# First layer of a four-layer graph network: where TensorE issues the second product of the next step

### What does this kernel compute?

```python
def ssp(x):
    return jax.nn.softplus(x) - LOG2
f = ssp(edge_feats @ We1 + be1)          # first product
f = ssp(f @ We2 + be2)                   # second product
h = node_feats @ Wn + bn
msg = h[src] * f                         # gather and message
agg = jax.ops.segment_sum(msg, dst, num_segments=node_feats.shape[0])
out = ssp(agg @ Wc + bc)
return out @ Wo + bo
```

### Which lines change?

In the first layer's steps with sorting, the call `second_product(at(1))` moves from the head of the step to behind the window sum. `first_product` now stands at the head. Nothing else differs, and every wait and every product stays as it was.

```diff
                 def body(at):
                     g, u, phase = at(0), at.unit(), at.t % SLOTS
-                    second_product(at(1))
                     first_product(at(3), at(4))
                     if g:
                         rows_ready(0, g)
                         pe.wait_ge(s_oh, g.n + 1)
                         pe.wait_ge(s_added, g.n + 3)
                         sum_window(0, g, g.slot, ps_agg[g.odd]).then_inc(s_agg, 1)
+                    second_product(at(1))
                     if u and at.t >= 0:
                         if phase == 0:
                             count_before(u)
```

### Where does the old version spend its time?

The page is one execution under the profiler, slowest core; times in us unless marked ns, Lnnn a source line. Parts: engine busy times, 40 slices in busy tenths (PEclk is TensorE's granted clock), DMA queues, the critical chain, the costliest instruction groups (busy, mean ns, idle before and its releaser), DMA issues.

```text
span 8111.3 us, 123380 instructions
## 1 busy us (share of the span) xinstructions
PE 5545.5 (68%) x28784; PEld 4200.2 (52%) x28802; DVE 4223.8 (52%) x14855; ACT 2567.1 (32%) x8147; POOL 5780.9 (71%) x4759
## 2 busy tenths in 40 slices
PE   3777787777784777884677789666665655566555
PEld 3555555555553544432544447555555555555554
DVE  7677777776655444557444556333333333333333
ACT  1444444444435665544222223111111111111111
POOL 3777777777745777752777770788888888888882
PEclk9888888888865788875778895555555555555555
DMA  1322222222212222221332220333333333333333
GB/s 49 113 49 50 50 49 50 49 49 47 47 22 61 63 62 62 60 47 51 64 64 63 62 55 27 23 22 22 22 22 22 22 22 22 22 22 22 22 22 86
DMA packets 524637, 357.60 MB, mean 44 GB/s; under 512 B 344934, under 2 KB 442376, under 8 KB 524042
## 3 DMA queue, kind: packets, MB, share of 16 engines
q0 software_dynamic: 326208, 154.97, 20.3%
q1 hardware_dynamic: 195886, 198.49, 7.6%
q10 hardware_dynamic: 2198, 0.27, 0.0%
HBM read 269.30 MB, written 84.07 MB: 44 GB/s over the span
## 4 chain that ended last, share of the span: by engine, by line
DMA 30%; PE 25%; POOL 21%; issue 14%; DVE 7%; ACT 2%; DVEq 1%; SPq 0%; POOLq 0%; ACTq 0%
DMA acc<-aggT,to_idx 15%; POOL acc L826 13%; DMA gath<-table,idx 12%; POOL gath L766 8%; PE ps L1910 7%; PE ps L1946 3%; PE ps L1881 2%; PE ps L1984 2%; PE ps L1896 2%; PE ps L1999 1%; PE ps L2002 1%; DMA table<-work 1%; PE ps L1864 1%; DVE hT L1379 1%; DMA aggT<-acc 1%
## 5 line engine op out<-in xcount | busy, mean ns | idle before, releaser
L766 POOL DMA_INDIRECT gath<-table,idx x3156 | 3269.2, 1036 | 1187.2 <-issue 1096.2
L826 POOL DMA_INDIRECT acc<-aggT,to_idx x1564 | 2417.5, 1546 | 694.3 <-issue 476.0
L2159 PE MATMUL ps<-ident,aggT 128*128 128x128 f32 x1564 | 415.3, 419 | 1144.2 <-DVE aggT L1751 1144.2
L1122 ACT ACTIVATE aggT<-ps 128x512 f32<-128x512 f32 x391 | 233.5, 597 | 2541.7 <-PE ps L2183 2541.7
L1780 DVE TENSOR_TENSOR to_idx<-later,aggT 128x4 int32<-128x4 f32 x391 | 63.6, 163 | 1703.1 <-DMA acc<-aggT,to_idx 1703.0
L2159 PEld LDWEIGHTS ps<-ident,aggT 128*128 128x128 f32 x1564 | 273.0, 213 | 1240.8 <-issue 1240.8
L1910 PE MATMUL ps<-onehot,gath 128*64 128x128 f32 x3184 | 547.5, 328 | 510.0 <-DMA gath<-table,idx 509.3
L2183 PE MATMUL ps<-aggT,onehot 128*128 128x128 f32 x3128 | 773.2, 427 | 3.4 <-DVE aggT L1765 3.0
L1559 DVE TENSOR_SCALAR work<-iota_w,hT 128x32 bf16<-128x32 f16 (+11 forms) x2400 | 580.8, 302 | 315.4 <-PE ps L2002 312.1
L1910 PEld LDWEIGHTS ps<-onehot,gath 128*64 128x64 f32 x3184 | 441.2, 166 | 569.1 <-DMA gath<-table,idx 565.8
L2166 PEld LDWEIGHTS ps<-aggT 128*128 128x128 f32 x3128 | 709.7, 331 | 5.4 <-issue 4.3
(11 more groups left out here) (287 smaller groups left out, 9390.2 us busy)
## 6 DMA issues: line engine op xcount, KB each, us to landing
hT<-cell_rows SPq DMA_DIRECT2D x240, 312.5 KB
gath<-table,idx POOLq DMA_INDIRECT x3156
hT<-in_edge_attr SPq DMA_DIRECT2D x390, 128.0 KB
acc<-aggT,to_idx POOLq DMA_INDIRECT x1564, 3.2
acc<-zeros SPq DMA_DIRECT2D x104, 125.0 KB
aggT<-table SPq DMA_DIRECT2D x391, 32.0 KB, 1.8
table<-work SPq DMA_DIRECT2D x100, 125.0 KB
aggT<-acc SPq DMA_DIRECT2D x100, 125.0 KB
```

The lines of the kernel that those rows point to most:

```text
L766: nc.gpsimd.indirect_dma_start(out=gath[g.slot][:, j * D:(j + 1) * D], out_offset=None, in_=table[L][:, :], in_offset=bass.IndirectOffsetO ...
L826: nc.gpsimd.indirect_dma_start(out=acc[j][:, :], out_offset=bass.IndirectOffsetOnAxis(ap=to_idx[g.slot][:, j:j + 1], axis=0), in_=total[g. ...
L2159: ins = T.transpose(ps_src[n.slot][:, j * P:(j + 1) * P], srcs[n.slot][:, j:j + 1].to_broadcast([P, P]), ident[:, :])
```

### What were the times without the change?

| | |
|---|---|
| time, median of 3 | 8123.06 us (8096.43 to 8129.72) |
| profiled execution: time | 8113.43 us |
| its span | 8111.3 us |
| first to last L1451 (391 steps) | 217.1 to 2333.3 us |
| granted TensorE clock, in windows of 200 us from 500 to 1700 us | 0.80 to 0.84 |
| PE busy in 200 us (700:900) | 160.86 us |
| POOL busy in 200 us (700:900), x149 | 154.65 us |
| window sum, first issue to the next matmul: lower clock, full clock | 1.27 us (1514.19 to 1515.46), 1.02 us (1524.58 to 1525.60) |
| second product, first issue to its end: lower clock, full clock | 1.22 us (1511.75 to 1512.97), 0.71 us (1523.28 to 1523.99) |

### What did the forecast say?

The prediction took GpSimd's gathers as the pace, overtaken by the closed loop at the lower clock: three steps about 17.0 us against 16.3, +68 us over 96 units, giving 8190 us, range 8115 to 8310.

### Faster or slower?

Slower: a run takes 2.9% more time than it did.

The changed kernel takes 8349.19 us (median of 4 runs, 8340.74 to 8356.80), the kernel before 8120.83 us on the same chip: ratio 1.0286, 95% interval 1.0261 to 1.0310. It is 228 us slower.

A forecast was written before the change was run, and what follows sets the result against it.

The forecast's parts named there:

- the loop that it named: First layer: sum of g waits for its one-hot, second product of g+1 for that sum, next softplus and one-hot for that product.
- the window sum at the lower clock: TensorE's sum of a step, taken as 1.27 us at the lower clock, against 1.02 with the full clock.
- the share of time at the lower clock: TensorE in the first layer: a clock of 0.82, a bit over a third of the time at the lower level.
- GpSimd sets the pace before: First layer: gathers fill 1301 of 1300 us, 5.40 us a step against 5.43 real, at most 10 us to win.
- The closed loop as the cost: Steps with sorting: three steps take about 17.0 us against 16.3, +68 us over 96 units.
- The loop's length at either clock: One turn of the loop: 6.0 us at the lower clock, about 6.9 in phase 2, about 5.3 at the full clock.
- three steps at the lower clock: Three steps with sorting, phase 2 included: some 18.7 us against GpSimd's 16.2.
- The steps without sorting stay near GpSimd's pace: Last 103 steps of the first layer: no sorting between softplus and one-hot, so they stay near GpSimd's pace.
- The other side: ScalarE stages gather indices earlier; if GpSimd's 1.05 us hides a wait, a step falls to about 5.25 us, kernel 8055 us.

### Why was the prediction wrong, though the loop that it named was the cause?

The prediction was 8190 us (8115 to 8310), slower by 68 us; it came to 8349 us, slower by 228. The main cause is the one it named: with the second product of step g+1 behind the sum of step g, the sum's wait for that step's messages and one-hot closes a ring through TensorE, ScalarE and VectorE. The steps with sorting take 6.13 us, where before GpSimd's gathers set them at 5.35 us. Two terms of the sum were too small: the window sum at the lower clock, and the share of time at the lower clock. The number that shows the cause: with the sum of the step before put in the same place, so that TensorE issues the same products in the same order but finds the sum's inputs ready, the kernel took 8105.75 us against 8106.12 before (ratio 0.9999, interval 0.9989 to 1.0008). The sums' waiting fell from 341.5 us to 0.0, both in 700 to 2000 us.

Point by point:

- **GpSimd sets the pace before, so little can be won.** Held. The prediction said that GpSimd fills its time and at most 10 us are to be won. With the two products at the head merely swapped, GpSimd filled 1000 of 1000 us and the kernel took 8100.92 us, 0.07% under before with an interval across 1. The prediction had the step at 5.40 to 5.43 us, a mean over steps with and without sorting; those with sorting take 5.35, those behind 5.64. That is 0.08 us too high for the base, 23 us over 287 steps.
- **The closed loop as the cost.** Held, as above. With the one-hot built ahead of the softplus, which takes 0.68 us out of the loop, the steps with sorting fell by 0.49 us; the clock and the gathers changed with it, so this number agrees with the loop but does not price it.
- **The loop's length at either clock.** This is the first step that failed. The prediction took the eight products of the sum at the lower clock as 1.27 us, from a record of 1.34 us. That record had part of its products at each clock. The granted clock of its two parts in the kernel before, and that of a whole sum in the changed kernel (the third number from the end of each line):

```profile
1514.19:1514.74 0.55, 0.55 (x4) 0.55 (x4) 0.16 (x1) 0.45 (x3) 0.41 (x1) 0.50 0.08 19
1514.75:1515.46 0.71, 0.71 (x7) 0.54 (x6) 0.28 (x1) 0.68 (x3) 0.55 (x1) 1.00 0.27 33
```

```profile
1501.95:1503.82 1.87, 1.87 (x8) 1.54 (x9) 0.87 (x3) 0.00 (x0) 1.47 (x2) 0.50 0.05 11
```

  The sum wholly at the lower clock has a record of 1.94 us and 1.87 us to the next product. From the sum's start to ScalarE's magnitude the changed kernel takes 3.16 us where all of it is at the lower clock and 1.76 us where all of it is at the full one (means of 61 and 36 steps, 500 to 1740 us). The prediction had 2.6 and 1.8. The term was too short by 0.6 us a step.
- **The share of the lower clock.** This step failed too: it carried the 0.82 of the kernel before over to the changed one. The granted clock in the steps with sorting was 0.71 to 0.77, so that about half the time is at 1.2 GHz instead of a bit over a third. With small products put in front of the sum, where TensorE waited, the clock rose to 0.90 and the ratio to before fell from 1.0286 to 1.0138, some 120 us. So about half of the loss goes away with the clock. But the clock is a multiplier of the ring and no cause of its own: with the two head products swapped it was 0.75 (700 to 900 us), and nothing was lost. The Trainium skill, TensorE: Matmul & The Clock Gate, section What's actually happening, says that the throttled state is the default and that activity releases it; the kernel with the added products agrees, with 0.90 against 0.74. Why the clock fell stays open. The sum's wait alone does not order the kernels: in 700 to 2000 us the sums waited 54.3 us before at a clock of 0.82, 132.7 us with the head products swapped at 0.76, 341.5 us in the changed kernel at 0.75, and 364.6 us with the one-hot built early at 0.81.
- **The sum with both terms mended.** The prediction's own terms for three steps at the lower clock add up to 6.0 + 6.0 + 6.9 = 18.9 us, not to its 18.7. With 0.6 us more for each sum it is 20.6 (3 x 0.57 = 1.7); at the full clock 16.1 as predicted. Half the time at each gives 18.35 us; measured, 3 x 6.13 = 18.4. Against 16.05 before that is +221 us over 96 units. The longer sum alone, at a clock of 0.82, gives +160 us, and the lower clock alone +139: either would have stayed in the range, and only the two together leave it. That the mended sum comes this close is partly luck, as it takes each term from a few rows.
- **The steps without sorting stay near GpSimd's pace.** Held: 5.64 to 5.77 us, 14 us over 103 steps.
- **The other side** (gather indices staged earlier, 8055 us) did not come about. In the changed kernel the indices came late: GpSimd waited 181.8 us for them in 1300 us. Where the loop is open and the transposes still stand early, the kernel gained nothing that can be told from zero.

### What carries over to other kernels?

On an engine that works its list in order, a product placed behind a wait inherits the wait. Before moving a call, follow from its result through the other engines; if the path comes back to the wait now in front of it within the same step, the step can be no shorter than that ring, however idle each engine looks. If a wait must stand ahead, let it be for the step before: that alone gave back the whole 2.9%. And when TensorE is part of a ring, price it at its lower clock from a record that lies wholly in it, and give the share of that clock a range of its own: it went from 0.82 to 0.75 in granted clock with this change, and to 0.76 when merely the two products at the head changed places.

### What did the runs show of the hardware?

- A record of a group of matmuls can lie across a change of clock. Eight identical products of the sum took 1.06, 1.34 and 1.94 us. The first and last are the full and the lower clock; in the middle one the granted clock went from 0.50 to 1.00, and it is no price for either.
- Some VectorE operations stretch GpSimd's gathers. A gather over which the counting one-hots and the destination one-hot ran back to back (1.89 us) took 2.83 us instead of 0.95, and 14 of 123 gathers did so; moving one 0.68 us operation behind four others made a step 0.69 us longer. The Trainium skill, SBUF — State Buffer, section Who interferes with whom, says that a VectorE instruction with two SBUF inputs contends with a GpSimd instruction that reads SBUF; the trace agrees, 2.83 - 0.95 = 1.88 us against 1.89 us of VectorE's work. That this contention is the mechanism, and that the second input is what matters, was not isolated by a run.
- The changed kernel got faster when 2,080 products that nothing reads were added to it: from 1.0286 to 1.0138 of the time before, as the granted clock rose from 0.74 to 0.90 (700 to 900 us).
